# Neighbour sums of a graph network: each gather of 128 rows issued as two gathers of 64 rows

## The chip, the cores and the metric

The kernel runs on one core of a Trainium2 chip. The metric is the device time of one execution in microseconds (us). A program of TensorE (PE), VectorE (DVE), ScalarE (ACT), GpSimd (POOL) and SyncE (SP) instructions is launched once for the whole computation.

## What is computed

A graph of 12500 nodes with 128 float32 features each and 200000 edges goes through two residual blocks. The first is a two-layer attention network over the edges, the second a mean over the neighbours. The second block holds the change:

```python
h = jnp.maximum(_layernorm(x, axis=-1), 0.0)
x = x + _L1_gnn_ref(h, L1_gnn_W, L1_gnn_b, src, dst)

def _L1_gnn_ref(x, W, b, edge_src, edge_dst):
    neigh_sum = jax.ops.segment_sum(x[edge_src], edge_dst, num_segments=n)
    deg = jax.ops.segment_sum(jnp.ones((edge_dst.shape[0],), x.dtype), edge_dst, num_segments=n)
    neigh_mean = neigh_sum / jnp.maximum(deg, 1.0)[:, None]
    h = x + neigh_mean
    return jax.nn.relu(h @ W + b)
```

The edges come sorted by their destination. For every edge the row `h[src]` is fetched, and the rows that share a destination are added up.

## The kernel before

The 12500 nodes are 98 blocks of 128, and the edges are taken in steps: a step is up to 128 edges whose destinations lie in one block of nodes. There are 1664 steps. `plan_steps` works out the steps on the chip and writes tables to HBM by batches of 16 steps (104 batches): `index_tab` (104 x 128 x 16, the source node of each edge, int32), `dst_tab` (the place of the destination within its block) and `block_tab` (the block of each step). Its own gathers, 13 of them with 2 KB a row, stand at L240.

Then come a layer norm, two rounds of attention (`attention`, whose gathers at L927 fetch 128 rows of 1 KB for each of 1664 steps in each round), a second layer norm, which writes the normed rows to `h_tab` in HBM (128 floats, 512 bytes, a row), then `neighbour_sums`, and last `finish`, which divides, projects and stores. Each function is a block of its own: the next starts when all engines are done with the one before.

`neighbour_sums` is the function that the change touches. Its four engines each run a loop over pairs of batches (52 turns; `par` is which of the two), and are tied by semaphores:

- SyncE loads for each batch the tables `index` (L1294), `dstc` (L1296) and `blk` (L1298) into one of two buffers. It starts on batch k once the additions of batch k - 2 are done. All three add to the semaphore `tabs_in[par]`.
- GpSimd waits for the tables, and then issues for each of the 16 steps one indirect DMA (L1313): it reads 128 row numbers from a column of `index`, one on each partition, and fetches those 128 rows of `h_tab` to the 128 partitions of `got[:, g, j, 0:128]`. `got` holds the 16 steps of a batch, four groups of four. Before a group it waits until the sums of the same group one batch earlier are made. Column 128 of `got` is set to one, once, so that the degree is counted along.
- VectorE builds for each group of four steps the selectors `sel` (L1347), four 128 x 128 matrices of zeros and ones that say which edge belongs to which node of the block. After each pair of matmuls it adds the two results to the accumulator of their blocks (L1357).
- TensorE multiplies for each step the selector with the gathered rows (L1331, 128 x 129 float32) once the step's gather has landed (`got_in[n]`, one semaphore for each of the 16 places) and once the place in PSUM is free.

The order on GpSimd is the order of the steps, so all gathers pass through one queue in turn. The destination of a gather is all 128 partitions, the first axis of `got`.

Of the kernel before, what the change touches and what calls it, by code (L numbers as in the profile page):

```python
# [21 lines left out]
I32 = mybir.dt.int32  # L22
# [5 lines left out]
P = 128  # L28
D = 128
# [12 lines left out]
BATCH = 16  # L42
# [720 lines left out]
def fetch_places(engine, tab, at, most):  # L763

    _, vals = engine.bass.values_load_multi_w_load_instructions(
        tab[0:1, at:at + GROUP], engines=[engine.engine], min_val=0, max_val=most,
        skip_runtime_bounds_check_because="plan_steps counts at most BLOCKS pair ends")
    return vals


def waits(engine, sem, value):

    if not isinstance(value, int) or value > 0:
        engine.wait_ge(sem, value)


def wait_alone(engine, sem, value, passed):


    if isinstance(value, int):  # L780
        waits(engine, sem, value)
        return
    engine.wait_ge(sem, value)
    engine.sem_inc(passed, 1)
# [476 lines left out]
def neighbour_sums(nc, C):  # L1261

    with ExitStack() as st:
        K = Kit(nc, st, "s_")
        depth = 2
        index = K.sb("index", [P, 2, BATCH], I32)
        blk = K.sb("blk", [1, 2, BATCH], I32)
        dstc = K.sb("dstc", [P, 2, BATCH])
        got = K.sb("got", [P, GPB, GROUP, AW])
        sel = K.sb("sel", [P, 2, GROUP, P])  # L1270
        sum_ps = [K.ps(f"sum_ps{i}", [P, 2, 2 * P]) for i in range(2)]
        tabs_in = [K.sem(f"tabs_in{i}") for i in range(2)]
        got_in = [K.gather_sem(C.root, f"got_in{i}") for i in range(BATCH)]
        cleared = K.sem("cleared")
        passed = K.sem("passed")
        sel_ready = K.sem("sel_ready")
        pair_summed = K.sem("pair_summed")
        step_added = K.sem("step_added")
        block = K.block()
        acc = C.acc[:, :, :].rearrange("p b w -> p (b w)")  # L1280

        def batches(engine, emit):
            for par in range(2):
                emit(0, par)
            with engine.Fori(1, NBATCH // 2) as pair:
                for par in range(2):
                    emit(pair * 2, par)

        @block.sync
        def _(sp):  # L1290
            def emit(k0, par):
                k = k0 + par
                waits(sp, step_added, k * BATCH - BATCH)
                sp.dma_start(index[:, par, :], C.index_tab[bass.ds(k, 1), :, :]  # L1294
                             .rearrange("b p j -> (b p) j")).then_inc(tabs_in[par], 16)
                sp.dma_start(dstc[:, par, :], C.dst_tab[bass.ds(k, 1), :, :]  # L1296
                             .rearrange("b p j -> (b p) j")).then_inc(tabs_in[par], 16)
                sp.dma_start(blk[0:1, par, :], C.block_tab[bass.ds(k, 1), 1, :]).then_inc(tabs_in[par], 16)  # L1298
            batches(sp, emit)

        @block.gpsimd
        def _(pool):
            pool.memset(got[:, :, :, D], 1.0).then_inc(cleared, 1)

            def emit(k0, par):
                k = k0 + par
                pool.wait_ge(tabs_in[par], k0 * 24 + 48)
                for g in range(GPB):

                    wait_alone(pool, pair_summed, k * (BATCH // 2) + (g * GROUP - BATCH + GROUP) // 2, passed)  # L1310
                    for j in range(GROUP):
                        n = g * GROUP + j
                        pool.indirect_dma_start(  # L1313
                            got[:, g, j, 0:D], None, C.h_tab,
                            bass.IndirectOffsetOnAxis(ap=index[:, par, n:n + 1], axis=0)).then_inc(got_in[n], 16)
            batches(pool, emit)

        @block.tensor
        def _(pe):
            pe.wait_ge(cleared, 2)  # L1320

            def emit(k0, par):
                k = k0 + par
                for g in range(GPB):
                    pe.wait_ge(sel_ready, k * GPB + (g + 1))
                    for j in range(GROUP):
                        n = g * GROUP + j
                        pe.wait_ge(got_in[n], k * 16 + 16)
                        if j % 2 == 0:
                            waits(pe, step_added, k * BATCH + (n - 2))  # L1330
                        mm = pe.matmul(sum_ps[j // 2][:, j % 2, 0:AW], sel[:, g % 2, j, :], got[:, g, j, :],  # L1331
                                       start=True, stop=True)
                        if j % 2 == 1:
                            mm.then_inc(pair_summed, 1)
            batches(pe, emit)

        @block.vector
        def _(dve):
            dve.memset(C.acc[:, :, :], 0.0).then_inc(cleared, 1)
            dve.wait_ge(cleared, 2)  # L1340

            def emit(k0, par):
                k = k0 + par
                dve.wait_ge(tabs_in[par], k0 * 24 + 48)
                for g in range(GPB):
                    waits(dve, pair_summed, k * (BATCH // 2) + (g * GROUP - GROUP) // 2)
                    dve.tensor_tensor(sel[:, g % 2, :, :], C.iota_free[:, :].unsqueeze(1).to_broadcast([P, GROUP, P]),  # L1347
                                      dstc[:, par, g * GROUP:(g + 1) * GROUP].unsqueeze(2).to_broadcast([P, GROUP, P]),
                                      ALU.is_equal).then_inc(sel_ready, 1)
                    place = fetch_places(dve, blk[:, par, :], g * GROUP, BLOCKS * AW)  # L1350
                    for j in range(GROUP):
                        n = g * GROUP + j
                        if j % 2 == 0:
                            dve.wait_ge(pair_summed, k * (BATCH // 2) + (n // 2 + 1))
                        waits(dve, step_added, k * BATCH + n)
                        a = acc[:, bass.ds(place[j], AW)]
                        dve.tensor_tensor(a, a, sum_ps[j // 2][:, j % 2, 0:AW], ALU.add).then_inc(step_added, 1)  # L1357
            batches(dve, emit)
# [103 lines left out]
def gnn(nc, x, src, dst, etype, weight, rel_emb, wv, bv, w0, b0, a1w, a1b, a2w, a2b, gw, gb, w1, b1, out):  # L1462
# [3 lines left out]
    with ExitStack() as st:  # L1466
# [28 lines left out]
        with ExitStack() as att:  # L1495
# [8 lines left out]
            for layer in range(LAYERS):  # L1504
# [3 lines left out]
                combine(nc, C, layer)  # L1508
        layer_norm(nc, C, "l1_", x, True)
        neighbour_sums(nc, C)  # L1510
        finish(nc, C, w1, b1, out)

# [21 lines left out]
```

## Time and profile before

| | us |
|---|---|
| median of 2 runs | 7900.78 (7898.26 to 7903.31) |
| span of the profiled execution | 7930.5 |
| planning and first layer norm (stretch from 0 to 394) | 394 |
| attention, two rounds, with what lies between (394 to 5470) | 5076 |
| second layer norm (5470 to 5675) | 205 |
| neighbour sums (5675 to 7767) | 2092 |
| last function (7767 to 7930) | 163 |

The profile is that of one execution; its own time is its span, 7930.5 us, some 30 us over the median of the timed runs. In its rows PE is TensorE's matmuls, PEld its weight loads, DVE is VectorE, ACT is ScalarE, POOL is GpSimd, SPq is SyncE's queue, and L1313 is line 1313 of the kernel. In a group of instructions the first number after the bar is the busy time in us, the next the mean of one in ns, and after the second bar stands the idle time of the engine just before them with what ended most of it; "issue" means that the engine waited for nothing that the profile shows. For a gather, the instruction's own time on POOL is that of issuing it; the data land later.

### The profile page before, as it was taken

How to read it: one execution, taken by the hardware profiler on the slowest of the kernel's cores; microseconds unless marked ns; L12 is line 12 of the kernel's file. 1: busy time of each engine (PE TensorE's matmuls, PEld its weight loads, DVE VectorE, ACT ScalarE, POOL GpSimd, SP SyncE). 2: the span in 40 equal slices, each digit the busy share in tenths (PEclk: the TensorE clock that was granted, in tenths of full speed). 3: DMA queues.
4: the chain of work that ended last, by engine and by line, in shares of the span. 5: the costliest groups of instructions: out<-in, count | busy, mean ns of one | idle time of the engine just before them, and what ended most of it. 6: DMA issues, size and time to landing. Idle time of an engine off the chain costs nothing. (4 is left out here: it accounts for less than half of the span.)

```text
span 7930.5 us, 194551 instructions
## 1 busy us (share of the span) xinstructions
PE 6038.0 (76%) x46725; PEld 5005.7 (63%) x46725; DVE 5353.8 (68%) x15840; ACT 3711.5 (47%) x19399; POOL 4926.4 (62%) x5032
## 2 busy tenths in 40 slices
PE   1589999999999958999999999996155555555554
PEld 0278888888888835888888888885133333333332
DVE  3878888888888877888888888887533333333334
ACT  0367777777777744777777777775000000000002
POOL 0066667666666614766666666663277777777771
PEclk9999999999999979999999999997555555555556
DMA  5344454445445434455445444454322222222223
GB/s 122 104 129 140 138 140 138 137 139 140 137 140 140 135 106 139 137 140 141 137 139 139 141 138 138 139 138 122 101 53 53 53 53 53 53 53 53 53 53 107
DMA packets 709911, 894.58 MB, mean 113 GB/s; under 512 B 326064, under 2 KB 455000, under 8 KB 709848
## 3 DMA queue, kind: packets, MB, share of 16 engines
q0 software_dynamic: 214032, 548.99, 25.0%
q1 hardware_dynamic: 495815, 344.88, 16.0%
q8 instruction: 24, 0.39, 0.0%
q14 instruction: 40, 0.32, 0.0%
HBM read 824.24 MB, written 68.91 MB: 113 GB/s over the span
## 5 line engine op out<-in xcount | busy, mean ns | idle before, releaser
L927 POOL DMA_INDIRECT a_got<-source_tab,a_index x3328 | 3323.6, 999 | 1514.0 <-issue 1002.2
L964 PE MATMUL a_z_ps<-rel_tabs,a_hot 128*128 128x256 bf16 x16640 | 2387.2, 275 | 55.6 <-DVE a_hot L1069 39.9
L1331 PE MATMUL s_sum_ps<-s_got,s_sel 128*128 128x129 f32 x3328 | 1148.2, 478 | 1125.4 <-DVE s_sel L1347 910.7
L1313 POOL DMA_INDIRECT s_got<-h_tab,s_index x1664 | 1584.4, 952 | 509.9 <-issue 434.4
L1331 PEld LDWEIGHTS s_sum_ps<-s_got,s_sel 128*128 128x128 f32 x3328 | 800.9, 318 | 1472.6 <-DVE acc L1357 705.3
L964 PEld LDWEIGHTS a_z_ps<-rel_tabs,a_hot 128*128 128x128 bf16 x16640 | 1466.6, 98 | 253.4 <-issue 64.1
L1357 DVE TENSOR_TENSOR acc<-acc,s_sum_ps 128x129 f32 x1664 | 481.9, 290 | 1332.3 <-PE s_sum_ps L1331 1215.6
L1069 DVE TENSOR_SCALAR a_hot<-a_row_sb,iota_part 128x512 bf16<-128x512 bf16 x3336 | 1234.6, 371 | 183.1 <-DMA a_row_sb<-row_tab 182.5
L974 PE MATMUL a_z_ps<-a_got,ident 128*128 128x128 f32 x6656 | 1079.0, 292 | 256.0 <-DMA a_got<-source_tab,a_index 249.0
L1015 ACT ACTIVATE a_msg<-a_msg,a_wgt 128x128 f32<-128x128 f32 x3328 | 1064.4, 403 | 155.6 <-DVE a_wgt L1139 155.6
L1101 DVE SCALAR_TENSOR_TENSOR acc<-acc,a_shrink,a_sum_ps 128x129 f32 x3328 | 1109.9, 334 | 9.3 <-DVE acc L1101 2.4
L968 PE MATMUL a_z_ps<-node_q,a_hot 128*128 x9984 | 1106.7, 220 | 0.0
L974 PEld LDWEIGHTS a_z_ps<-a_got,ident 128*128 128x128 f32 x6656 | 861.1, 191 | 358.6 <-DMA a_got<-source_tab,a_index 346.1
L1049 ACT ACTIVATE a_bent<-a_z_ps 128x512 f32<-128x512 f32 x832 | 497.0, 597 | 1226.7 <-PE a_z_ps L974 1172.0
L1423 ACT ACTIVATE f_x_now<-acc 128x128 f32<-128x128 f32 x1 | 0.3, 309 | 2183.6 <-DVE acc L1448 2183.6
L948 PE MATMUL a_sum_ps<-a_msg,a_sel 128*128 128x129 f32 x6656 | 983.2, 288 | 31.1 <-DVE acc L1101 18.1
L1024 ACT ACTIVATE a_bent<-a_bent 128x128 f32<-128x128 f32 x3328 | 999.2, 329 | 0.0
L968 PEld LDWEIGHTS a_z_ps<-node_q,a_hot 128*128 128x128 bf16 x9984 | 842.2, 98 | 79.0
L948 PEld LDWEIGHTS a_sum_ps<-a_msg,a_sel 128*128 128x128 f32 x6656 | 844.8, 194 | 61.6 <-DVE acc L1101 19.2
L1052 ACT ACTIVATE a_unread<-a_z_ps 128x128 bf16<-128x128 f32 x3328 | 870.6, 284 | 0.0
L1108 DVE TENSOR_TENSOR a_bent<-a_bent,a_sign 128x512 f32<-128x512 f32 x832 | 576.9, 693 | 404.1 <-ACT a_bent L1049 391.9
L1024 ACT ACTIVATION_READ_ACCUMULATOR a_bent<-a_bent 128x1 f32 x3328 | 734.4, 221 | 0.0
(194 smaller groups left out, 5218.7 us busy)
## 6 DMA issues: line engine op xcount, KB each, us to landing
a_row_sb<-row_tab SPq DMA_DIRECT2D x834, 256.0 KB
a_got<-source_tab,a_index POOLq DMA_INDIRECT x3328
s_got<-h_tab,s_index POOLq DMA_INDIRECT x1664, 2.5
source_tab<-n_out SPq DMA_DIRECT2D x196, 128.0 KB, 1.7
own_tab<-n_out SPq DMA_DIRECT2D x196, 64.0 KB, 1.5
m_own<-own_tab SPq DMA_DIRECT2D x28, 448.0 KB, 3.7
a_gate<-gate_tab SPq DMA_DIRECT2D x416, 8.0 KB
skip_tab<-l_other SPq DMA_DIRECT2D x1, 6272.0 KB
```

Source lines behind the costliest of these rows:

```text
L927: pool.indirect_dma_start(got[:, g % 2, j, :, :].rearrange("p f d -> p (f d)"), None, C.source_tab, bass.IndirectOffsetOnAxis(ap=index[:, ...
L948: mm = pe.matmul(sum_ps[j // 2][:, j % 2, 0:AW], sel[:, g % 2, j, :], msg[:, par, g * GROUP + j, :], start=True, stop=True)
L964: pe.matmul(z_ps[g % 2][:, j, :], hot[:, g % 2, pack, j, :], C.rel_tabs[:, n, :, :].rearrange("p f d -> p (f d)"), start=(n == 0 and j % 2 ...
L968: pe.matmul(z_ps[g % 2][:, j, 0:D], hot[:, g % 2, 3, j, :], node_q[:, bass.ds(place[j] + s * D, D)], start=False, stop=False, skip_group_c ...
L974: last_mm = pe.matmul(z_ps[g % 2][:, j, 0:D], C.ident[:, :], got[:, g % 2, j, 0, :], start=False, stop=True, skip_group_check=True)
L1015: act.activation(msg[:, par, n, 0:D], msg[:, par, n, 0:D], ACT.Copy, scale=wgt[:, par, 0, n:n + 1])
L1024: total = act.activation(bent[:, j, :], bent[:, j, :], ACT.Copy, accum_out=bent_sum[:, at, n:n + 1])
L1052: total = act.activation(unread[:, g % 2, j, :], z_ps[g % 2][:, j, 0:D], ACT.Copy, scale=0.6, accum_out=straight_sum[:, par, n:n + 1])
L1069: hots = dve.tensor_scalar(hot[:, g % 2, pack, :, :], keys, C.iota_part[:, pack % 3:pack % 3 + 1], None, ALU.is_equal)
L1101: dve.scalar_tensor_tensor(out=a, in0=a, scalar=shrink[:, par, n:n + 1], in1=sum_ps[j // 2][:, j % 2, 0:AW], op0=ALU.mult, op1=ALU.add).th ...
L1313: pool.indirect_dma_start(got[:, g, j, 0:D], None, C.h_tab, bass.IndirectOffsetOnAxis(ap=index[:, par, n:n + 1], axis=0)).then_inc(got_in[ ...
L1331: mm = pe.matmul(sum_ps[j // 2][:, j % 2, 0:AW], sel[:, g % 2, j, :], got[:, g, j, :], start=True, stop=True)
```

## The change

Each gather of 128 rows is issued as two gathers of 64 rows, one for partitions 0 to 63 of the destination and one for partitions 64 to 127. Both add 16 to the semaphore of the step, so that TensorE waits for 32 in each batch instead of 16. The index table is held on 64 partitions, with the two halves side by side in each row, so that both gathers read their 64 row numbers from partitions 0 to 63. The loads of the other tables, the matmuls, the selectors and the additions stay.

```diff
-        index = K.sb("index", [P, 2, BATCH], I32)
+        index = K.sb("index", [P // 2, 2, 2, BATCH], I32)
...
-                sp.dma_start(index[:, par, :], C.index_tab[bass.ds(k, 1), :, :]
-                             .rearrange("b p j -> (b p) j")).then_inc(tabs_in[par], 16)
+                sp.dma_start(index[:, par, :, :], C.index_tab[bass.ds(k, 1), :, :]
+                             .rearrange("b (h p) j -> p (b h) j", h=2)).then_inc(tabs_in[par], 16)
...
-                        pool.indirect_dma_start(
-                            got[:, g, j, 0:D], None, C.h_tab,
-                            bass.IndirectOffsetOnAxis(ap=index[:, par, n:n + 1], axis=0)).then_inc(got_in[n], 16)
+                        for h in range(2):
+                            pool.indirect_dma_start(
+                                got[h * P // 2:(h + 1) * P // 2, g, j, 0:D], None, C.h_tab,
+                                bass.IndirectOffsetOnAxis(ap=index[:, par, h, n:n + 1], axis=0)
+                            ).then_inc(got_in[n], 16)
...
-                        pe.wait_ge(got_in[n], k * 16 + 16)
+                        pe.wait_ge(got_in[n], k * 32 + 32)
```

## Rows read from the trace of the kernel before

**Rows 1.** The page: span, busy times by engine, and forty equal slices of it.

```profile
span 7930.5 us, 194551 instructions
...
POOL 0066667666666614766666666663277777777771
PEclk9999999999999979999999999997555555555556
DMA  5344454445445434455445444454322222222223
```

**Rows 2.** Busy time by stretch: attention, then the neighbour sums.

```profile
core 0: us, PE busy (x) PEld busy (x) DVE busy (x) ACT busy (x) POOL busy (x), PEclk, DMA share, GB/s
...
394.00:5470.00 5076.00, 4671.59 (x42665) 4092.12 (x42665) 4168.12 (x12568) 3543.96 (x18903) 3325.12 (x3333) 0.98 0.49 137
...
5675.00:7767.00 2092.00, 1146.19 (x3323) 799.76 (x3324) 746.08 (x2077) 0.00 (x0) 1584.43 (x1664) 0.50 0.21 53
```

**Rows 3.** Groups of instructions by line in the stretch from 5675 to 7767 us.

```profile
L1313 POOL DMA_INDIRECT s_got<-h_tab,s_index x1664 | 1584.4, 952 | 509.9 <-issue 434.4 <-PE s_sum_ps L1331 72.6 <-DMA s_blk<-block_tab 2.9
L1331 PE MATMUL s_sum_ps<-s_got,s_sel 128*128 128x129 f32 x3323 | 1146.4, 478 | 1124.6 <-DVE s_sel L1347 910.7 <-DMA s_got<-h_tab,s_index 196.2
...
L1357 DVE TENSOR_TENSOR acc<-acc,s_sum_ps 128x129 f32 x1660 | 480.8, 290 | 1328.7 <-PE s_sum_ps L1331 1212.3 <-DVE acc L1357 12.6 <-issue 1.7
L1347 DVE TENSOR_TENSOR s_sel<-iota_free,s_dstc 128x512 f32<-128x512 f32 x416 | 285.1, 685 | 16.1 <-issue 16.0
```

**Rows 4.** The gathers' own line, L1313: durations, starts, and the landing of the data.

```profile
L1313 POOL DMA_INDIRECT s_got<-h_tab,s_index x1664: 941/947/1442, 5675.5 to 7765.9; - x185
...
DMA to landing us min/median/max: 2.4/2.5/4.1
```

**Rows 5.** Waits in the stretch from 5675 to 7767 us: total us, times, longest.

```profile
DVE acc L1357 <- PE s_sum_ps L1331: 1212.3, 829, 2.4
...
PEld s_sum_ps L1331 <- DMA s_got<-h_tab,s_index: 306.3, 461, 2.1
...
PE s_sum_ps L1331 <- DMA s_got<-h_tab,s_index: 196.2, 544, 1.8
...
POOL s_got L1313 <- PE s_sum_ps L1331: 72.6, 238, 0.3
```

**Rows 6.** Timeline, one group of four steps: start, duration, instruction, idle time before.

```profile
6499.24 0.95 POOL L1313 DMA_INDIRECT s_got<-h_tab,s_index  x1 [0.30 <-issue]
...
6500.49 0.94 POOL L1313 DMA_INDIRECT s_got<-h_tab,s_index  x1 [0.30 <-issue]
...
6503.46 0.68 DVE L1347 TENSOR_TENSOR s_sel<-iota_free,s_dstc 128x512 f32<-128x512 f32 x1
6503.71 0.34 SPq L1294 DMA_DIRECT2D s_index<-index_tab  x1
...
6508.44 0.68 DVE L1347 TENSOR_TENSOR s_sel<-iota_free,s_dstc 128x512 f32<-128x512 f32 x1
```

**Rows 7.** Timeline of POOL: the longer gathers of two successive turns.

```profile
6524.24 1.11 POOL L1313 DMA_INDIRECT s_got<-h_tab,s_index  x1 [0.31 <-issue]
...
6564.42 1.24 POOL L1313 DMA_INDIRECT s_got<-h_tab,s_index  x1 [0.31 <-issue]
```

**Rows 8.** Other instructions of POOL: planning's gathers, attention's gathers, the smallest instruction.

```profile
L240 POOL DMA_INDIRECT p_steps<-edge_tab,p_tile_i x13: 942/945/1110, 39.9 to 55.1; - x13
...
L927 POOL DMA_INDIRECT a_got<-source_tab,a_index x3328: 941/949/2226, 394.4 to 5459.7; - x196
...
L133 POOL IOTA c_part_i<- 128x1 int32 x1 | 0.1, 123 | 0.0
```

## The prediction, made before the changed kernel was run

> **What bounds the kernel now.** I read the page first, then the stretches between the changed function's first and last instruction, the groups of instructions inside them, the changed line, the waits, and last the timeline of two groups of steps.
>
> The page gives a span of 7930.5 us, and its slices show a last quarter unlike the rest: GpSimd (POOL) at seven tenths, the DMA engines at two tenths [rows 1]. That is the function with the change. Its stretch lasts 2092 us; there GpSimd is busy 1584.43 us, TensorE 1146.19 us, VectorE 746.08 us, ScalarE not at all, the DMA engines 0.21 of the time, and TensorE's granted clock is 0.50, its lower level (1.2 GHz). The long stretch before, 5076 us of attention, has a gather loop of its own, which the change leaves alone [rows 2].
>
> GpSimd's busy time is 1664 gathers, 952 ns each, with 509.9 us idle between them, nearly all put down to issue. TensorE's work is 1146.4 us in 416 groups of four steps, 2.76 us a group; VectorE's is 480.8 us of additions and 285.1 us of selectors [rows 3]. The gathers run from 5675.5 us to 7765.9 us, plus 1.03 us for the last. That is 2091.4 us, or 1.257 us a gather, made of 0.952 us busy and 0.305 us idle (509.9 less 2.9 for the first tables, over 1664). The minimum is 941 ns and the median 947 ns [rows 4]. So nothing else paces GpSimd: it starts a gather every 1.25 us, whatever the others do. The reader should see the same in the timeline, two gathers 1.25 us apart, each behind 0.30 us of issue, and one group of four steps, from selector to selector, in 4.98 us, which is four gathers [rows 6].
>
> The others wait for GpSimd, not the other way round. TensorE and its weight loads wait 502.5 us directly for the gathered rows, and VectorE 1212.3 us for TensorE. GpSimd's only wait for others is 72.6 us over 238 times, 0.3 us at most, which is the ordinary gap under another name [rows 5]. The stage therefore lasts as many gathers as there are, times their pitch. Anything done to that product goes to the end of the kernel at once, since the last function begins only when this one is done.
>
> **The change part by part.**
>
> 1. *Twice as many gathers.* 1664 become 3328, each of 64 rows, 32 KB in place of 64 KB. The bytes, the table read and the destination are the same. New stage = 3328 x (busy of a 64-row gather + gap). Both terms are needed for 64 rows, and no row has a gather of fewer than 128 rows, so they are bounded.
>
> The gap. It is 0.30 us before a gather of this stage [rows 6], and is part of every gather in a straight row of them. I keep 0.305 us for each; it belongs to the instruction, since bytes and waits leave it alone. To halve it with the row count would take the second mechanism below.
>
> The busy time, upper end: unchanged, 0.952 us. The rows that speak for it are the three kinds of gather in this kernel, all of 128 rows, with 512 bytes a row here, 1 KB in attention and 2 KB in the planning stage. Their medians are 947, 949 and 945 ns [rows 4, 8]. Four times the bytes cost nothing, so the price belongs either to the instruction or to the number of rows. At the upper end the stage is 3328 x 1.257 = 4183 us, 2092 us more.
>
> Lower end: everything above the bare price of a GpSimd instruction goes with the rows. The smallest instruction, an iota of one column, takes 123 ns [rows 8]. That gives 0.12 + 0.83 / 2 = 0.54 us, a pitch of 0.84 us and a stage of 2800 us, 710 us more. With no fixed part in the busy time at all it is 0.476 + 0.305 = 0.781 us, 2599 us, 508 us more. Even then the gap, paid 1664 more times, costs 1664 x 0.305 = 508 us, and nothing covers it.
>
> My value: 0.88 us. The nearest row to a 32 KB gather is the 64 KB one, and halving and quartering from 256 KB down to 64 KB moved nothing, so I stay near the upper end. I take 0.07 us off because the row count is the one size that the trace never varies. This is a choice, not a measurement. Pitch 0.88 + 0.305 = 1.185 us; 3328 x 1.185 = 3944 us; 3944 - 2091 = 1853 us more.
>
> The Trainium skill, page "DMA: Bandwidth & Descriptors", section "Anatomy of one DMA — SWDGE (gpsimd) path", counts descriptor generation as a small part of a DMA's fixed cost and says that many descriptors can be emitted before the increment shows. By that rule the sum would be its upper end, about 2090 us more, and by the row-proportional reading of the trace 508 to 710 us; no run here shows a gather with another number of rows yet.
>
> 2. *Two transfers on one semaphore, and the doubled count.* TensorE now waits for 32 per use, so for both halves. A gather lands 2.5 us after issue [rows 4], and the second half is issued one pitch behind the first. Inside the stage that delay is a shift, not a cost per step: it shows once, at the end, at most 2.5 us. Were the landing time to double it would again cost some 2.5 us once. What GpSimd waits for (the sums of a group one batch earlier) has 12 or more steps of slack, 28 us at the new pitch, so no new wait forms. I cost it at nothing.
>
> 3. *The index table in another shape.* It is still one transfer of 128 runs of 64 bytes, now into 64 partitions with two runs each. SyncE issues it at 6503.71 us [rows 6]. The last gather of the batch that had just been added started at 6499.24 us, so the next batch's first started at 6500.49 us and the batch that needs these tables starts 20 us after that, at 6520.5 us: some 16 us of cover, where 64 KB of gathered rows land in 2.5 us [rows 4]. With the longer batches the cover grows. Nothing. If the cover were gone it would be a few us in each of 104 batches. SyncE issues the same three transfers a batch, and no other queue is passed.
>
> 4. *A longer loop body on GpSimd*, 64 gathers in place of 32. The body now shows one longer gather per turn: 1.11 us at 6524.24 us and 1.24 us at 6564.42 us, 40.2 us apart, which is 32 gathers [rows 7]. Two such per turn instead of one would add 0.2 to 0.3 us x 52, 10 to 16 us. The mean of 1.257 us against the bare pitch of 1.25 us already holds one share per gather, so it is in the sum.
>
> 5. *TensorE and VectorE* do the same work. At 2.76 us a group against 4.98 us now and some 9.5 us then, they idle more. TensorE is already at its lower level in this stage [rows 2], so it has no clock to lose. Attention, its own gathers, and the last function keep their times.
>
> The sum against the profiled span: 7930.5 + 1853 = 9783 us. The runs shown have a median of 7900.8 us, 30 us (0.4%) below the span; 7900.8 + 1853 = 9754 us, which I give as 9750 us.
>
> **The rivals.**
>
> *A, the forecast: the price is mostly the instruction's.* A 64-row gather is busy 0.80 to 0.96 us, a stage of 3677 to 4210 us, so 9490 to 10020 us. For it: the price that ignores the bytes. Against it: the rows were never varied. Chance 0.62.
>
> *B, the price goes largely with the rows.* Busy 0.48 to 0.80 us; with 0.66 us in the middle the pitch is 0.965 us, the stage 3212 us, the kernel 9020 us; the whole case runs from 8410 to 9490 us. For it: if GpSimd handles each row by itself, whatever its bytes, the equal medians of three kinds of 128-row gather come out just the same. Chance 0.31.
>
> *C, not slower: two halves cost no more than one whole.* This needs the gap to shrink with the rows too, or to vanish behind the first half's transfer. The kernel is within 2% once the pitch is under (2091 + 158) / 3328 = 0.676 us, faster by over 2% under (2091 - 158) / 3328 = 0.581 us; the plain halves, 0.628 us, give 7900 us. TensorE's 2.76 us a group would let a faster GpSimd show. Against it: a gap of 0.305 us in front of each gather leaves 0.37 us for the busy part at the first point, less than half of today's. Chance 0.03, of which 0.02 is no change and 0.01 faster. The Trainium skill's page "Perfetto Trace Analysis", section "DMA Optimizations", says that where DMA engines are generally idle, smaller chunks may start sooner and finish the whole task sooner; the engines are idle here (0.21 busy [rows 2]), but the stage waits for GpSimd's issue, so by the trace the rule does not bear and it would give this case's 7900 us at best.
>
> *D, a 64-row gather is dearer than a 128-row one*, because it is laid out less evenly over the DMA engines or because the doubled body is no longer held. Taking 1.11 us, the slow gather of the timeline [rows 7], for each: 3328 x 1.415 = 4709 us, 10520 us. Chance 0.04.
>
> **How the numbers follow.** The point is A's, 9750 us. The range reaches down through the greater part of B to 8800 us (a busy time of 0.59 us) and up past the unchanged price, 9993 us, to 10050 us for a slow gather more per turn. Left out are B's low end (about 0.09), C (0.03) and most of D (0.04). About 2% (158 us) is what a measurement can tell from no change. Slower 0.97, same 0.02, faster 0.01: A, B and D are all slower by 500 us or more.
>
> **What would show it.** In the profile of the changed kernel: 3328 gathers on the changed line, their mean (0.88 us by A, under 0.8 us by B, 1.0 us or more by D) and the gap before them (0.30 us, or about half by C); the stage's length as 3328 times their sum; TensorE's and VectorE's busy times unchanged, with longer idle times that end on the gather; no new wait of GpSimd; the index transfer with no one waiting for it; the 5076 us before and the last 163 us as they are. I am wrong if GpSimd is no longer the engine that the stage waits for, or if the gap moves.

## The result, and the profile after

| | before | after |
|---|---|---|
| median of the timed runs, us | 7900.78 | 9843.67 (9841.19 to 9846.14) |
| span of the profiled execution, us | 7930.5 | 9839.4 |
| neighbour sums, first gather to end of the last, us | 2091.4 | 4016.1 |
| gathers in it | 1664 | 3328 |
| pitch of a gather, us | 1.257 | 1.207 |

The changed kernel is slower, by a ratio of 1.2456 (95% interval 1.2432 to 1.2479), 1943 us. The page of its profile: the span, then the slices, where the last seventeen of forty are now the neighbour sums and the last function.

```profile
span 9839.4 us, 196215 instructions
...
POOL 0266666666624666666666077777777777777772
PEclk9999999999979999999999555555555555555556
DMA  4444444444434444444444411111111111111113
```

GpSimd shows the same seven tenths as before [rows 1], only for far longer, while the DMA engines fall from two tenths to one. The stretches answer to [rows 2]; the columns are us, then the busy time of PE, PEld, DVE, ACT and POOL, the granted clock, the DMA share and GB/s.

```profile
394.00:5455.00 5061.00, 4653.68 (x42667) 4080.87 (x42668) 4166.96 (x12568) 3541.66 (x18903) 3317.83 (x3333) 0.98 0.47 137
...
5660.00:9677.00 4017.00, 1323.79 (x3326) 832.74 (x3326) 746.83 (x2079) 0.00 (x0) 3001.15 (x3328) 0.50 0.11 28
9677.00:9839.00 162.00, 69.20 (x297) 40.86 (x297) 81.09 (x204) 52.07 (x197) 0.00 (x0) 0.72 0.43 120
```

Attention took 5061 us instead of 5076, the last function 162 instead of 163. The stretch with the change took 1925 us more. GpSimd's and TensorE's groups of instructions in that stretch, and then the gathers' own line with minimum, median and maximum in ns and the landing in us:

```profile
L1314 POOL DMA_INDIRECT s_got<-h_tab,s_index x3328 | 3001.2, 902 | 1018.1 <-issue 1014.9 <-DMA s_blk<-block_tab 3.1
L1333 PE MATMUL s_sum_ps<-s_got,s_sel 128*128 128x129 f32 x3326 | 1323.8, 501 | 2871.6 <-DMA s_got<-h_tab,s_index 2339.0 <-DVE s_sel L1349 532.5
```

```profile
L1314 POOL DMA_INDIRECT s_got<-h_tab,s_index x3328: 893/899/1188, 5660.2 to 9675.4; - x196
...
DMA to landing us min/median/max: 2.2/2.3/3.2
```

A gather of half the rows is 5% shorter on the engine: mean 902 ns against 952, median 899 against 947 [rows 4]. The idle time before each is 1014.9 / 3328 = 0.305 us, as before. The waits of the same stretch (total us, times, longest) show where the others' time went:

```profile
DVE acc L1359 <- PE s_sum_ps L1333: 3137.4, 831, 4.3
PE s_sum_ps L1333 <- DMA s_got<-h_tab,s_index: 2339.0, 1473, 2.5
PEld s_sum_ps L1333 <- DMA s_got<-h_tab,s_index: 1683.6, 938, 2.8
```

TensorE and its loads waited 502.5 us for gathered rows before [rows 5] and 4022.6 us now; each figure adds up two rows that run side by side, so it can exceed the length of the stage. GpSimd's short waits for TensorE are gone. GpSimd's timeline over two turns of the loop, the longer gathers only, with what lies between left out:

```profile
6513.31 1.03 POOL L1314 DMA_INDIRECT s_got<-h_tab,s_index  x1 [0.30 <-issue]
...
6590.54 1.03 POOL L1314 DMA_INDIRECT s_got<-h_tab,s_index  x1 [0.30 <-issue]
```

They are 77.2 us apart, which is 64 gathers: still one longer gather per turn of the doubled body, not two.

### The profile page after: what moved, and what is told of

Same layout as the page of the kernel before. It is cut to its first block and busy times, and to the rows that moved or that the text cites. A ratio compares the mean times of both kernels' runs of the same rounds, so it can differ in the third digit from the quotient of the medians.

```text
span 9839.4 us, 196215 instructions
## 1 busy us (share of the span) xinstructions
PE 6197.4 (63%) x46725; PEld 5027.8 (51%) x46725; DVE 5353.0 (54%) x15840; ACT 3709.1 (38%) x19399; POOL 6335.9 (64%) x6696
## 5 line engine op out<-in xcount | busy, mean ns | idle before, releaser
L1314 POOL DMA_INDIRECT s_got<-h_tab,s_index x3328 | 3001.2, 902 | 1018.1 <-issue 1014.9
L1333 PE MATMUL s_sum_ps<-s_got,s_sel 128*128 128x129 f32 x3328 | 1324.6, 501 | 2873.2 <-DMA s_got<-h_tab,s_index 2340.6
L1333 PEld LDWEIGHTS s_sum_ps<-s_got,s_sel 128*128 128x128 f32 x3328 | 833.2, 311 | 3364.4 <-DMA s_got<-h_tab,s_index 1685.4
```

What stands on the lines that cost most here:

```text
L1314: pool.indirect_dma_start(got[h * P // 2:(h + 1) * P // 2, g, j, 0:D], None, C.h_tab, bass.IndirectOffsetOnAxis(ap=index[:, par, h, n:n + ...
```

## The experiments

**One gather of 64 rows a step.** The changed kernel without its second half gathers; `got` is filled with ones first, so that the other half holds something (these lines are left out below).

```diff
...
-                        for h in range(2):
+                        for h in range(1):
...
-                        pe.wait_ge(got_in[n], k * 32 + 32)
+                        pe.wait_ge(got_in[n], k * 16 + 16)
```

> The changed kernel with only the first of its two 64-row gathers per step: 1664 gathers of 64 rows, the split index table kept, all matmuls and additions kept. It leaves out the rows of partitions 64 to 127, so half of the edges are not summed. Theory 1 (the stage is the number of gathers times their pitch on GpSimd): 1664 x (0.902 + 0.305) = 2008 us for the stage, 83 us less than before, the kernel near 7820 us, 1% faster than before and 2000 us under the changed kernel. Rival 2 (the split index table or the 64-partition form costs something of its own in the stage): the pitch above 1.21 us or waits of GpSimd on tables, a stage over 2091 us. Rival 3 (the consumers would be next to bind): a stage that stays at 2091 us with GpSimd waiting for TensorE.

Measured: 7850.96 us against 7926.49 us for the kernel before on the same chip, a ratio of 0.990 (0.988 to 0.992), 76 us less. The gathers' line and their group, and then the waits on GpSimd and TensorE's loads in the stage:

```profile
L1317 POOL DMA_INDIRECT s_got<-h_tab,s_index x1664: 893/899/1320, 5677.7 to 7693.4; - x185
```

```profile
L1317 POOL DMA_INDIRECT s_got<-h_tab,s_index x1664 | 1509.3, 907 | 508.7 <-issue 434.1 <-PE s_sum_ps L1336 52.5 <-DMA s_blk<-block_tab 22.1
```

```profile
PEld s_sum_ps L1336 <- DVE acc L1362: 695.8, 353, 2.1
POOL s_got L1317 <- issue: 428.3, 1404, 0.3
PEld s_sum_ps L1336 <- DMA s_got<-h_tab,s_index: 268.6, 426, 0.9
```

Same table layout, same form of gather, same matmuls and additions as in the changed kernel, and some 1990 us less than it. The stage lasts 2016.6 us, a pitch of 1.212 us, where 2008 us were expected; the mean gather was 907 ns, not 902. A part of the idle time now stands against the tables, 22.1 us over 69 gathers, but that is 0.32 us each, the ordinary gap under another name, and all of it together is still 0.306 us a gather. So neither the split index table nor the 64-partition form costs anything of its own; the extra 1664 instructions do. Rivals 2 and 3 fall: the consumers followed the shorter pitch at once.

**Every gather of 128 rows twice.** The kernel before with a second copy of each gather into a spare buffer.

```diff
                         pool.indirect_dma_start(
                             got[:, g, j, 0:D], None, C.h_tab,
                             bass.IndirectOffsetOnAxis(ap=index[:, par, n:n + 1], axis=0)).then_inc(got_in[n], 16)
+                        pool.indirect_dma_start(
+                            again[:, g, j, :], None, C.h_tab,
+                            bass.IndirectOffsetOnAxis(ap=index[:, par, n:n + 1], axis=0)).then_inc(got_in[n], 16)
...
-                        pe.wait_ge(got_in[n], k * 16 + 16)
+                        pe.wait_ge(got_in[n], k * 32 + 32)
```

> The kernel before with every gather of 128 rows issued twice, the second time into a spare buffer that nobody reads; TensorE waits for both. 3328 gathers of 128 rows. It separates the number of gathers from their size. Theory 1: 3328 x 1.257 = 4183 us, 2092 us more than before, kernel near 9990 us, which is 150 us above the changed kernel; twice the bytes cost nothing beyond that. Rival (moving the rows has a part in the time): more than 10100 us, or gathers that land later than 2.5 us and a longer busy time.

Measured: 9999.62 us (one run). The groups of GpSimd, and the stage's stretch:

```profile
L1317 POOL DMA_INDIRECT s_again<-h_tab,s_index x1664 | 1578.8, 949 | 507.1 <-issue 507.1
L1314 POOL DMA_INDIRECT s_got<-h_tab,s_index x1664 | 1570.1, 944 | 509.5 <-issue 506.8 <-DMA s_blk<-block_tab 2.7
```

```profile
5675.00:9839.00 4164.00, 1323.73 (x3326) 832.90 (x3326) 746.76 (x2079) 0.00 (x0) 3148.87 (x3328) 0.50 0.21 53
```

This splits the change in two. Doubling the number of gathers alone lengthens the stage from 2091 to 4163 us (first start 5675.6, last start 9837.5 us, plus 0.94), 2071 us. Halving each then gives back 3148.9 - 3001.2 = 148 us of busy time, and 4163 - 148 = 4015 us is the stage of the changed kernel, measured at 4016. Twice the rows and bytes cost no more than that: 53 GB/s here against 28 in the changed kernel, at a pitch 4% longer, and data that land in 2.5 us.

**Four gathers of 32 rows.** The changed kernel with `index` on 32 partitions in four parts.

```diff
...
-                        for h in range(2):
+                        for h in range(4):
                             pool.indirect_dma_start(
-                                got[h * P // 2:(h + 1) * P // 2, g, j, 0:D], None, C.h_tab,
+                                got[h * P // 4:(h + 1) * P // 4, g, j, 0:D], None, C.h_tab,
...
-                        pe.wait_ge(got_in[n], k * 32 + 32)
+                        pe.wait_ge(got_in[n], k * 64 + 64)
```

> Four gathers of 32 rows in place of two of 64: 6656 gathers. Theory 1 with a price linear in the rows (0.947 us at 128, 0.899 us at 64 rows, so 0.75 ns a row on 0.851 us): busy about 0.878 us, gap 0.305 us, stage 6656 x 1.183 = 7874 us, kernel near 13680 us. Rival (the price falls faster below 64 rows, as if rows were what is paid): busy 0.5 to 0.7 us, stage 5400 to 6700 us, kernel 11200 to 12500 us. Rival (the gap shrinks with the transfer): a gap of 0.15 us, kernel near 12650 us.

**The first 16 rows, and the first 96 rows, of each gather.** The kernel before, with the gather cut to fewer rows and `got` filled with ones first; the cut to 16 rows is shown, the one to 96 has 96 in both places.

```diff
...
-                            got[:, g, j, 0:D], None, C.h_tab,
-                            bass.IndirectOffsetOnAxis(ap=index[:, par, n:n + 1], axis=0)).then_inc(got_in[n], 16)
+                            got[0:16, g, j, 0:D], None, C.h_tab,
+                            bass.IndirectOffsetOnAxis(ap=index[0:16, par, n:n + 1], axis=0)).then_inc(got_in[n], 16)
```

> The kernel before with each gather cut to its first 16 rows (partitions 0 to 15), 1664 gathers, the index table as before; rows 16 to 127 are left out, so 7 of 8 edges are not summed. Theory 1 with the linear price: busy 0.851 + 16 x 0.00075 = 0.863 us, median; with the mean's 5 ns over the median the pitch is 1.173 us, the stage 1952 us, kernel near 7760 us. Rival (64 rows are a step, and a few rows are much cheaper): busy under 0.7 us, stage under 1680 us or the consumers' floor, kernel under 7490 us. Rival (the fixed part is smaller and the rows' part saturates): anything between, with a price not on the line through 947 and 899 ns.

> The kernel before with each gather cut to its first 96 rows, 1664 gathers; rows 96 to 127 are left out, so a quarter of the edges is not summed. Theory 1 with the linear price through 947 ns at 128 rows and 899 ns at 64: median busy 923 ns, gap 0.305 us, stage about 1664 x 1.233 = 2052 us. Rival (the price goes by powers of two or by how the rows spread over the DMA engines): a busy time off that line, above 947 ns or near 899 ns.

Measured: 13623.08 us with four gathers of 32 rows, 7762.27 us with 16 rows, 7851.68 us with 96 rows, one run each. The gathers' lines, 32, 16 and 96 rows in this order:

```profile
L1314 POOL DMA_INDIRECT s_got<-h_tab,s_index x6656: 857/862/1242, 5672.7 to 13453.9; - x196
```

```profile
L1316 POOL DMA_INDIRECT s_got<-h_tab,s_index x1664: 832/838/1278, 5680.6 to 7597.6; - x185
```

```profile
L1316 POOL DMA_INDIRECT s_got<-h_tab,s_index x1664: 906/913/1289, 5647.9 to 7687.1; - x185
```

| rows of a gather | 16 | 32 | 64 | 96 | 128 |
|---|---|---|---|---|---|
| median on GpSimd, ns | 838 | 862 | 899 | 913 | 947 |
| idle before it (total over number), us | 0.305 | 0.305 | 0.306 | 0.305 | 0.306 |

From 16 to 128 rows it is 109 ns for 112 rows, 0.97 ns a row, over some 822 ns that no row count took away. The 0.75 ns a row that two points had given, with 851 ns below them, missed by 10 to 25 ns: the expected 878, 863 and 923 ns were 862, 838 and 913. The measured points don't lie on one line either; 64 rows are 14 ns above the line through the ends. The rivals of a cheap small gather and of a shrinking gap fall by a wide margin: 16 rows still take 838 ns, and the gap is the same within 2 ns, whether 16 or 128 rows follow. The rival of a smaller fixed part holds as far as it goes, 822 ns in place of 851. Why 64 to 96 rows add only 14 ns and 96 to 128 add 34 stays open. The stage with 32 rows took 7782 us (5672.7 to 13453.9, plus the last) where 7874 were expected. With the gap, 1.13 us of the 1.25 us of a gather are paid whatever it fetches.

**Extra gathers in attention.** Attention issues its own 3328 gathers, but there TensorE is busy nearly all the time [rows 2]. Two more gathers of 64 rows a batch, behind the second and the fourth group, go into a buffer that nobody reads; TensorE waits for each with the last gather of its group:

```diff
+                    if g % 2 == 1:
+                        pool.indirect_dma_start(
+                            spare[:, :], None, C.source_tab,
+                            bass.IndirectOffsetOnAxis(ap=index[0:P // 2, par, g * GROUP:g * GROUP + 1], axis=0)
+                        ).then_inc(got_in[2 * GROUP - 1], 16)
...
-                            pe.wait_ge(got_in[g % 2 * GROUP + j], k0 * (16 * GPB // 2)
-                                       + (par * GPB // 2 + g // 2 + 1) * 16)
+                            per = 32 if g % 2 == 1 and j == GROUP - 1 else 16
+                            pe.wait_ge(got_in[g % 2 * GROUP + j], k0 * (per * GPB // 2)
+                                       + (par * GPB // 2 + g // 2 + 1) * per)
```

> The kernel before with extra gathers in attention, where GpSimd is not the only engine with little idle time: behind each second group of four, one more gather of 64 rows of 1 KB into a spare buffer that nobody reads; TensorE waits for it with the group's last gather. 416 extra gathers in the two rounds, 416 x 1.207 = 502 us of GpSimd's time. The neighbour sums are untouched. Theory 1 (an extra gather costs its pitch where GpSimd's issue sets the pace, and nothing where the engine has idle time of its own): a batch takes about 23.2 us there against 20.1 us of gathers, so 2.4 us more still fits; the kernel is within 60 us of before. Rival (every gather costs its pitch wherever it stands, since they all pass one queue): about 500 us more. Between them: a part of 502 us, by which a group's last rows come too late.

Measured: 8398.54 us against 7910.81, a ratio of 1.061 (1.059 to 1.063), 488 us more. That is my theory's failure here and nearly the rival's 500 us. GpSimd's group of attention in the kernel before, and then its groups in this one:

```profile
L927 POOL DMA_INDIRECT a_got<-source_tab,a_index x3328 | 3323.6, 999 | 1514.0 <-issue 1002.2 <-DVE a_msg L1118 508.1 <-DMA a_blk_q<-block_tab 3.7
```

```profile
L928 POOL DMA_INDIRECT a_got<-source_tab,a_index x3328 | 3459.2, 1039 | 1205.9 <-issue 1020.4 <-DVE a_msg L1125 182.0 <-DMA a_blk_q<-block_tab 3.5
...
L933 POOL DMA_INDIRECT a_spare<-source_tab,a_index x416 | 529.4, 1272 | 126.7 <-issue 111.2 <-DVE a_msg L1125 15.5
```

The idle time behind the messages did fall, from 508 us in the kernel before to 182 us. But an extra gather took 1272 ns on the mean instead of 902, and the regular ones 1039 ns instead of 999, 136 us in all. Two more runs asked which wait carries the cost.

**The same on a semaphore of their own, and only one a batch.** In the first, TensorE does not wait for the extra gathers, GpSimd does, half a batch later. The run differs in one thing more: its extra gathers fetch the fixed rows 0 to 63, not rows named by the index table.

```diff
...
-                        ).then_inc(got_in[2 * GROUP - 1], 16)
+                        ).then_inc(spare_in, 16)
```

> The 416 extra 64-row gathers of the run before, in the same places in attention, but on a semaphore of their own that only GpSimd waits for, half a batch later; TensorE no longer waits for them (their row numbers are the fixed ones 0 to 63). The run before cost 488 us for 416 extra gathers. Theory A (GpSimd's turn is what the loop over the two row buffers contains, so whatever lengthens it is paid): still about 450 to 500 us more than the kernel before. Theory B (what cost was TensorE's wait, 1.2 us later for the group's last rows, and GpSimd has the idle time): well under half, 0 to 200 us more, with the idle time of GpSimd behind the messages used up.

> The same as the run with 416 extra gathers on TensorE's semaphore, but only one a batch, behind the last group: 208 extra gathers of 64 rows, 208 x 1.207 = 251 us. If the cost is one for one (each extra gather shifts the loop of gathers, matmuls and messages): half of 488, about 245 us. If there is idle time that covers a first one and not a second (3 us a batch on the mean, 1.2 us used): clearly under 150 us. What GpSimd waits for the messages (508 us in the kernel before, 182 us with 416 extra gathers) should lie between.

Measured against 7895.06 us: 8220.54 us without TensorE's wait (ratio 1.041, 1.039 to 1.042, 325 us more), and 8299.15 us with one extra gather a batch (1.051, 1.049 to 1.053, 404 us more). The groups of GpSimd, the first kernel and then the second:

```profile
L933 POOL DMA_INDIRECT a_got<-source_tab,a_index x3328 | 3404.4, 1023 | 1046.9 <-issue 955.8 <-DVE a_msg L1131 86.7 <-DMA a_blk_q<-block_tab 4.4
```

```profile
L928 POOL DMA_INDIRECT a_got<-source_tab,a_index x3328 | 3524.3, 1059 | 1408.4 <-issue 1045.3 <-DVE a_msg L1126 359.6 <-DMA a_blk_q<-block_tab 3.4
...
L933 POOL DMA_INDIRECT a_spare<-source_tab,a_index x208 | 216.6, 1041 | 63.4 <-issue 61.8 <-DVE a_msg L1126 1.5
```

Neither theory holds. Without TensorE's wait, and with fixed row numbers, the cost is 163 us less than the 488, between the two forecasts. And 208 extra gathers cost 404 us, 1.94 us each, while 416 cost only 84 us more. One a batch was thus dearer than its own pitch: the regular gathers grew by 201 us (mean 999 to 1059 ns) and the extra ones brought 280 us with their gaps, while GpSimd's idle time before regular gathers fell by only 106 us (1514.0 to 1408.4).

TensorE's side tells where part of it went. The stretch of attention in the kernels with two extra gathers, with two on their own semaphore, and with one, in the columns of [rows 2]:

```profile
394.00:5951.00 5557.00, 4829.46 (x42662) 4182.63 (x42663) 4126.31 (x12568) 3535.49 (x18899) 3990.14 (x3749) 0.96 0.46 130
```

```profile
394.00:5770.00 5376.00, 4814.06 (x42660) 4135.55 (x42661) 4079.69 (x12568) 3537.99 (x18898) 3968.53 (x3750) 0.98 0.46 134
```

```profile
394.00:5844.00 5450.00, 4875.08 (x42662) 4218.25 (x42663) 4123.12 (x12568) 3535.31 (x18900) 3742.22 (x3541) 0.95 0.45 130
```

TensorE's idle time is 404 us in the kernel before [rows 2] and 728, 562 and 575 us here. Its granted clock fell from 0.98 to 0.96 and 0.95 in the two kernels where it waits for the extra rows, and stayed at 0.98 in the one where it does not. The share below 1 is time at the lower level (1.2 GHz, shown as 0.50), so by my estimate from these shares that is some 200 us before, some 440 and 550 us in the two, and 200 us in the other. With one extra gather a batch, TensorE's busy time grew by 203 us for the same matmuls, over half of the 374 us by which attention became longer. So the price of 1.94 us holds more than GpSimd's own time. That TensorE's wait is what brought the clock down is likely but not shown, since the run without the wait also fetched other rows.

What lengthens the gathers of attention, whose shortest take 940 to 942 ns as in the neighbour sums, and why one extra gather a batch costs more than half of what two cost, stays open. Shown is only that some 2.4 us of mean idle time a batch (1514.0 us less 3328 gaps of 0.305 us, over 208 batches; the 3 us expected had left out that attention's gathers take 999 ns on the mean) did not cover 1.2 us of added work.

## Where the prediction was right and where not, point by point

*What bounds the stage:* right. The stage is the number of gathers times their pitch in each run that varied the one or the other; by half the instructions at the same layout and form, it lost half its length.

*The gap, 0.305 us for every gather:* right in the changed kernel and in the five runs that changed the stage, 0.305 to 0.306 us; the shrinking gap that C needed is not there. Its place in the sum is 1664 x 0.305 = 508 us that no saving on rows could touch.

*The busy time, 0.88 us:* the term that was mis-sized. It is 0.902 us, 0.022 us x 3328 = 73 us of the 94 us by which 9750 us falls short. The chosen 70 ns off was more than half the rows take away, which is 44 to 50 ns (the medians of 128 and 64 rows differ by 45 to 48 ns, the means by 44 to 50). No row stood behind that choice, as the prediction said; its direction was right, and so was case A with its 0.80 to 0.96 us; B needed under 0.80 us, which not even 16 rows give.

The Trainium skill, page "DMA: Bandwidth & Descriptors", section "Anatomy of one DMA — SWDGE (gpsimd) path", holds that descriptor generation is a small part of a DMA's fixed cost and that many descriptors can be written before it shows. On the second point the trace comes near: 64 rows are 44 to 50 ns of 947. On the first it shows only that a gather keeps GpSimd busy for 838 to 947 ns, which is not small where GpSimd issues without a pause. The sum that the prediction drew from that page, about 2090 us more, is what the doubled 128-row gathers measured (2071 us); the changed kernel is 1925 us in the stage.

*The rest of the gap to 9750 us, 21 us:* the profiled execution of before lay 30 us above its median and the one after 4 us under its own, so the step from span to median was off by 34 us, against which attention ended 15 us earlier. In the spans the account closes within 1 us: 9839.4 - 7930.5 = 1908.9 us, which is 1924.7 us in the stage less the 15.3 us by which the first gather started earlier (5660.2 against 5675.5 us).

*Two transfers on one semaphore:* right; GpSimd has no wait for others but 3.1 us for the first tables. *The index table:* right; no wait on it shows, though SyncE's issue of it takes 0.62 us where it took 0.34. *The longer loop body:* the estimate of a second slow gather per turn was not borne out; one per turn of 64 remains.

*TensorE's busy time unchanged:* this missed. VectorE's is (746.83 us against 746.08), but TensorE's rose from 1146 to 1324 us for the same matmuls, each 501 ns in place of 478 [rows 3]. The run with doubled 128-row gathers has the same 1324 us, and so has the one with 32 rows (1324.35 us), while half the gathers gave 1130 us and 16 rows 1072 us. So it goes with the time between steps, up to some limit, and not with the halves. In the changed kernel's timeline every step's matmuls stand alone, 0.80 us a step (1664 x 0.80 = 1331 us); in the kernel before, those of two or three steps follow on one another. That they overlap where they do is my reading of it. All of it lies inside idle time.

*The rule on smaller chunks* (the Trainium skill, page "Perfetto Trace Analysis", section "DMA Optimizations"): a half does land sooner, 2.3 us after issue instead of 2.5, and the engines were idle enough. The 0.2 us were bought with 1.2 us of the issuing engine for each step, and that engine was the bound.

## What to carry to other kernels

An indirect gather of 16 to 128 rows cost its issuing engine here a near constant 1.13 us plus about 1 ns a row, and the same with 512 bytes, 1 KB or 2 KB a row: so where GpSimd's row is solid gathers, count instructions, and fill all 128 partitions of each before anything else. Splitting a transfer to have parts of it sooner is only for where the issuing engine has time. And idle time read as a mean over a loop with handshakes both ways is no proof of cover: one gather of 1.2 us in 2.4 us of mean idle time cost 1.9 us, part of it as a lower clock on another engine.

## What the runs showed that was not expected

The form of gather that takes 952 ns on the mean in the neighbour sums took 999 ns on the mean in attention, at most 2.2 us [rows 8], and 1059 ns on the mean when one more gather a batch shifted its place among the others' work. Its cost there depends on when it runs, by 200 us over 3328 gathers, with none of its operands changed. In the kernel before, the longer ones have fixed places: of the sixteen gathers of a batch the ninth takes 1259 ns on the mean and the twelfth 1148, all others 951 to 1004. Which instruction of another engine they meet there, no run separated.
